# One-core transformer block: row maxima carried to the query stacks by DMA, fourteen masks per batch on ScalarE, both norms on GpSimd, new orders

## The chip, the cores and the metric

The kernel runs on one core of one Trainium2 chip. The metric is device time in microseconds (us) of one execution. Engines: PE is TensorE (its weight loads are listed as PEld), DVE is VectorE, ACT is ScalarE, POOL is GpSimd, SP is SyncE, which here only issues DMAs. "Banks" are PSUM banks.

## The reference

Sixteen sequences ("batches") of 250 tokens with 128 features each. Three stages, each over all batches; cut to what matters:

```python
# 1. token stage, per batch: x (128, 250)
emb   = x.T @ w_emb.T + b_emb                               # 250 x 256
gates = softmax(relu(emb @ w1.T + b1) @ w2.T + b2)          # hidden width 512
y     = emb + emb * gates
h     = (y - mean(y)) * rsqrt(var(y) + 1e-5) * gamma + beta

# 2. latent attention, 16 heads of 16, causal, on layernorm(h)
c_kv   = x @ W_dkv.T                                        # 250 x 128
q      = x @ W_dq.T @ W_uq.T ; q_lat = q . k_eff            # per head
p      = softmax(causal(q_lat . c_kv / sqrt(16)))
h      = h + (p @ c_kv) . v_eff

# 3. feed-forward on layernorm(h), 256 -> 1024 -> 256
# both products use values rounded to 8-bit integers, with ONE scale
# for the whole tensor (its absolute maximum), so every batch must be ready
h = h + qlinear(gelu(qlinear(layernorm(h), w1, b1)), w2, b2)
```

## The kernel before

Stages 1 and 2 are one software pipeline over the 16 batches, function `attention` (L144 on). The quantised feed-forward follows as `feed_forward`; it starts when the last batch's second norm is known, and the change leaves it alone.

**Order.** Nothing is scheduled by a planner at run time. Each engine has its own program, written as calls of small helpers in three tables: `fill` (the first batches), `step(p0, p1, ...)`, repeated, in which each argument is a batch at another depth of the pipeline, and `drain`. Engines meet through semaphores alone (`wait(eng, sem, value)`), and each engine takes its own list strictly in order; so does the queue of SP.

**A batch, along its path.** PE `hidden`, `logit` and `embedding_rows` (fp32 matmuls); ACT `hidden` (relu) and `gate` (exponentials); DVE `gate_max`, `gated`, `gated_moments`, `centred`, `normalise` write the rows of `h2`. POOL `inverse_root` (L443 on: power -0.5 and a product) gives scale and shift. ACT `norm1` (L611) writes `n1`, PE `norm_t` turns it, ACT `norm_t` copies it out. PE `queries`, `latent`, `keys` follow; ACT `first_part`, DVE `split`, ACT `second_part`, POOL `third_part` cut queries and keys into three bf16 parts.

**Stacks.** `stacked` (L343 on) issues 12 DMAs per batch on SP's queue (128 KB each); they lay the parts into `q_stack` and `k_stack` (three buffers, by batch modulo 3): rows 0 to 95 hold six products of parts, so that one bf16 matmul of 96 rows gives a head's scores nearly at fp32 precision. PE `scores(b, g)` (L1434 on) makes four heads' raw scores into `ps_s`; DVE `maxima(b, g)` (L1034 on) adds the causal mask and reduces each row's maximum.

**The maxima's way back.** Two "pairs" of eight heads each. DVE `minus_maxima(b, pair)` writes the negated maximum as two bf16 parts into `neg_max` (L1052, L1055). PE `maxima_t` (L1446 on) turns that block, two transposes per pair, into a free corner of `ps_t`. DVE `max_row` (L1063) copies 16 rows by 250 out into the first head's columns of `q_stack`, rows 96 to 111, and `max_rows` (L1069) spreads them over the seven other heads of the pair. Matching rows of `k_stack` hold zeros and ones (`picks`, L903 to L910) so that each head sees its own two rows. PE `shifted(b, first, heads)` (L1452 on) then makes scores minus maximum, transposed, with 112 contraction rows:

```python
if masked_there:
    pe.wait_ge(s_mask, masks_laid(b, h))
else:
    wait(pe, s_exp, b.n * HEADS + h - 1)
```

**The mask.** For an even head, PE adds the causal mask by a third matmul of the identity and `diagonal` (L1473). For odd heads of batches 2 to 12 ACT lays it beforehand: `mask(b, h)` (L580 on) copies `diagonal` into the head's bank of `ps_t` (L584; two banks, by the head's parity), and the two matmuls add to it. ACT `exponentials` (L577) writes `probs`, two buffers of four heads, and PE `attend`, `attended_rows` and DVE `attention_rows` (L1078, L1081) finish the attention; POOL `residual` (L461) adds it to `h2`; DVE `residual_moments`, POOL `inverse_root`, ACT `norm2` (L624), DVE `norm2_range` prepare stage 3.

A "step" below is the time from one batch's pass through a point of the pipeline to the next one's, once it is full.

## Time and profile before

| | us |
|---|---|
| median of 3 runs (501.73 to 504.26) | 503.51 |
| the profiled execution, its own time | 503.9 |
| its span, first to last instruction | 502.0 |
| granted clock of TensorE, mean | 0.976 |

| engine | busy, us | share of the span | instructions |
|---|---|---|---|
| PE | 454.3 | 90% | 3782 |
| PEld | 362.5 | 72% | 3782 |
| DVE | 440.1 | 88% | 1784 |
| ACT | 366.2 | 73% | 750 |
| POOL | 114.8 | 23% | 163 |

The shares are means over the pipeline (until about 410 us) and the feed-forward, which have different limits; what the change can be worth has to be read from the pipeline alone. The ends of matmuls are modelled and overlap, so a PE that is busy all the time may still have room between its starts.

### The profile page before, as it was taken

To read this page: it belongs to the slowest core of one execution; us is meant where nothing else is said; L and a number is where in the kernel's file an instruction comes from. 1 tells how busy PE (TensorE), PEld (TensorE's weight loads), DVE (VectorE), ACT (ScalarE), POOL (GpSimd) and SP (SyncE) were. 2 spreads that over 40 slices of the span, in tenths; PEclk is the share of its full clock that TensorE was granted. 3 is DMA by queue.
4 is the path that set the end of the run, shared out by engine and by line. 5 is a ranking of instruction groups with operands and counts; after the bars stand their busy time and mean duration, and the time that the engine had idled before them with its cause. 6 is when DMAs were issued, how large, how long until landed. Compare 5 with 4: busy or idle time off the path is not lost. (4 is left out here: it accounts for less than half of the span.)

```text
span 502.0 us, 11966 instructions
## 1 busy us (share of the span) xinstructions
PE 454.3 (90%) x3782; PEld 362.5 (72%) x3782; DVE 440.1 (88%) x1784; ACT 366.2 (73%) x750; POOL 114.8 (23%) x163
## 2 busy tenths in 40 slices
PE   5988799999999999999999999999898838883997
PEld 5766588888878787888878787888676624331996
DVE  3768999999999999999999999999998656999675
ACT  1244677698888888898878889887866645995980
POOL 4012212222223222223313122222221127300000
PEclk9999999999999999999999999999999967997899
DMA  8809557093744738191845547273672000000244
GB/s 234 295 4 123 89 71 95 21 109 48 81 75 55 90 40 110 19 126 37 93 58 72 79 51 97 31 115 50 92 102 27 2 1 1 1 0 1 81 124 124
DMA packets 38899, 36.68 MB, mean 73 GB/s; under 512 B 4243, under 2 KB 38326, under 8 KB 38838
## 3 DMA queue, kind: packets, MB, share of 16 engines
q1 hardware_dynamic: 37862, 34.87, 46.1%
q10 hardware_dynamic: 976, 1.05, 0.7%
q8 instruction: 32, 0.52, 0.5%
q14 instruction: 29, 0.24, 0.3%
HBM read 6.65 MB, written 4.10 MB: 21 GB/s over the span
## 5 line engine op out<-in xcount | busy, mean ns | idle before, releaser
L577 ACT ACTIVATE probs<-ps_t 125x375 f32<-125x375 f32 x256 | 116.3, 484 | 30.2 <-PE ps_t L1473 19.4
L1044 DVE CUSTOM_DVE_ANT_0 masked<-ps_s,causal 125x250 bf16<-125x250 f32 x256 | 91.3, 414 | 0.0
L449 POOL TENSOR_TENSOR rstd<-var_eps,minus_half 125x2 f32<-125x2 f32 x48 | 34.6, 720 | 196.7 <-DVE var_eps L1024 71.2
L1468 PE MATMUL ps_t<-q_stack,k_stack 112*125 112x250 bf16 x256 | 70.2, 280 | 2.5 <-ACT probs L577 1.3
L1380 PE MATMUL bank_a<-w_sb,hid_t 128*125 128x256 f32 x256 | 61.0, 382 | 1.4 <-ACT hid_t L559 1.4
L1040 DVE CUSTOM_DVE_ANT_0 masked<-ps_s,causal 125x125 bf16<-125x125 f32 x256 | 58.4, 285 | 4.4 <-PE ps_s L1443 2.8
L1470 PE MATMUL ps_t<-q_stack,k_stack 112*125 112x125 bf16 x256 | 55.2, 218 | 0.0
L465 POOL TENSOR_TENSOR parts<-rest,parts 128x500 bf16<-128x500 f32 x32 | 35.3, 1104 | 83.0 <-ACT parts L608 83.0
L1486 PE MATMUL ps_y<-probs,values 125*32 125x250 f32 (+1 forms) x1024 | 53.2, 327 | 0.8 <-ACT probs L577 0.5
L1380 PEld LDWEIGHTS bank_a<-w_sb,hid_t 128*125 128x125 f32 x256 | 45.8, 188 | 8.4 <-ACT hid_t L559 2.6
L1442 PE MATMUL ps_s<-k_stack,q_stack 96*125 96x125 bf16 x256 | 47.3, 225 | 4.7 <-DVE score_max L1044 2.2
L1443 PE MATMUL ps_s<-k_stack,q_stack 96*125 96x250 bf16 x256 | 48.9, 272 | 0.0
L1473 PE MATMUL ps_t<-diagonal,ident_bf 125*125 125x250 bf16 x168 | 45.7, 272 | 0.0
L584 ACT ACTIVATE ps_t<-diagonal 125x375 f32<-125x375 bf16 x88 | 43.1, 490 | 2.4
L1468 PEld LDWEIGHTS ps_t<-q_stack,k_stack 112*125 112x125 bf16 x256 | 34.9, 136 | 12.5 <-issue 9.8
L1442 PEld LDWEIGHTS ps_s<-k_stack,q_stack 96*125 96x125 bf16 x256 | 34.1, 137 | 12.2 <-DVE score_max L1044 7.1
L2051 ACT ACTIVATE gelu<-ps_h,bias,columns 128x1000 f32<-128x1000 f32 x32 | 35.1, 1192 | 8.2 <-PE ps_h L2194 8.1
L1486 PEld LDWEIGHTS ps_y<-probs,values 125*32 125x32 f32 x1024 | 26.8, 108 | 18.6 <-issue 1.0
L1470 PEld LDWEIGHTS ps_t<-q_stack,k_stack 112*125 112x125 bf16 x256 | 35.1, 137 | 5.4
L1353 PE MATMUL bank_a<-x_sb,w_hx 128*128 128x250 f32 x128 | 35.5, 405 | 3.2 <-DVE rest L1031 2.4
L2103 DVE TENSOR_REDUCE g_absmax<-gelu 128x1 f32<-128x2000 f32 (+1 forms) x17 | 34.9, 2103 | 3.8 <-ACT gelu L2051 3.8
L559 ACT ACTIVATE hid_t<-bank_a,b_h 128x250 f32<-128x250 f32 x64 | 26.5, 469 | 13.9 <-PE bank_a L1353 13.8
(170 smaller groups left out, 1027.1 us busy)
## 6 DMA issues: line engine op xcount, KB each, us to landing
q_stack<-parts SPq DMA_DIRECT2D x96, 128.0 KB, 4.2
k_stack<-parts SPq DMA_DIRECT2D x96, 128.0 KB, 5.3
out<-h SPq DMA_DIRECT2D x16, 224.0 KB
n_rows<-f_w_t SPq DMA_DIRECT2D x2, 1024.0 KB, 9.4
x_sb<-x SPq DMA_DIRECT2D x2, 750.0 KB, 10.4
n_rows<-w_t ACTq DMA_DIRECT2D x1, 512.0 KB, 3.4
w_sb<-w_t SPq DMA_DIRECT2D x1, 512.0 KB
out<-h SPq DMA_DIRECT2D x16, 26.0 KB
```

What stands on the lines that cost most here:

```text
L577: act.activation(probs[g % 2][:, :, j, :], ps_t[0:TT, h % 2, 0:3 * TT], ACT.Exp, scale=HEAD_DIM ** -0.5).then_inc(s_exp, 1)
L584: act.activation(ps_t[0:TT, h % 2, 0:3 * TT], diagonal[:, :, :].rearrange("p a n -> p (a n)"), ACT.Copy).then_inc(s_mask, 1)
L1040: dve.tensor_tensor_reduce(masked[:, j, 0:TT], ps_s[0:TT, 0, j * TT:(j + 1) * TT], causal[:, TT:SEQ], 1.0, LOWEST, ALU.add, ALU.max, score ...
L1044: dve.tensor_tensor_reduce(masked[:, j, TT:], ps_s[0:TT, 1 + j // 2, j % 2 * SEQ:(j % 2 + 1) * SEQ], causal[:, :], 1.0, LOWEST, ALU.add, A ...
L1353: mm = pe.matmul(hid_bank[pair][:, k * SEQ:(k + 1) * SEQ], w_hx[:, h * P:(h + 1) * P], x_sb[:, b.n, :], start=True, stop=True)
L1380: mm = pe.matmul(logit_bank[0:TT, t * DIM:(t + 1) * DIM], hid_t[:, c, t * TT:(t + 1) * TT], w2_sb[:, c, :], start=(t == 0 and c == 0), sto ...
L1442: pe.matmul(ps_s[0:TT, 0, j * TT:(j + 1) * TT], q[:, 0:TT], k[:, 0:TT], start=True, stop=True)
L1443: mm = pe.matmul(ps_s[0:TT, 1 + j // 2, j % 2 * SEQ:(j % 2 + 1) * SEQ], q[:, TT:SEQ], k[:, 0:SEQ], start=True, stop=True)
L1468: pe.matmul(ps_t[0:TT, h % 2, TT:3 * TT], k[:, 0:TT], q[:, 0:SEQ], start=not masked_there, stop=False, skip_group_check=True)
L1470: mm = pe.matmul(ps_t[0:TT, h % 2, 0:TT], k[:, TT:SEQ], q[:, TT:SEQ], start=False, stop=masked_there, skip_group_check=True)
L1473: mm = pe.matmul(ps_t[0:TT, h % 2, 0:SEQ], ident_bf[0:TT, 0:TT], diagonal[:, 0:2, :], start=False, stop=True, skip_group_check=True)
L1486: mm = pe.matmul(ps_y[SLOT * j:SLOT * (j + 1), col + t * TT:col + SEQ], values[b.parity][:, t, h, :], p, start=(t == 0), stop=(t == TILES ...
```

## The change

**Maxima by DMA.** `neg_max` is now 128 partitions by 2 pairs by 128 columns, ordered (part, head, tile). `maxima_t`, `max_row`, `max_rows` and `picks` are gone. On SP's queue `turned_maxima` issues a transposing DMA of the pair's 128 x 128 block into `max_t`, and `max_rows` a second DMA that lays its 32 lines as two rows (96 and 97) over the pair's eight heads; `shifted` now contracts 98 rows and waits for that DMA. The rows of `k_stack` that meet them are all ones, set once by three memsets on POOL.

```diff
+            def turned_maxima(b, pair):
+                wait(sp, s_neg_max[pair], b.n + 1)
+                wait(sp, s_max_rows[pair], 16 * b.n)
+                sp.dma_start_transpose(max_t[:, pair, :], neg_max[:, pair, :]).then_inc(s_max_t[pair], 16)
+            def max_rows(b, pair):
+                wait(sp, s_shift_mm, (b.n - STACKS + 1) * HEADS)
+                wait(sp, s_max_t[pair], 16 * (b.n + 1))
+                heads = q_stack[b.third][MAX_ROW:MAX_ROW + 2, pair * MAX_HEADS:(pair + 1) * MAX_HEADS, :, :]
+                sp.dma_start(heads.rearrange("p h t n -> p (h t) n"), max_t[0:MAX_ROWS, pair, :])\
+                    .then_inc(s_max_rows[pair], 16)
...
+            for i in range(STACKS):
+                wait(pool, s_pick, i)
+                pool.memset(k_stack[i][MAX_ROW:MAX_ROW + 2, :, :, :].bitcast(F32), TWO_ONES).then_inc(s_pick, 1)
...
-            def maxima_t(b, pair):
-                wait(pe, s_neg_max, 2 * b.n + pair + 1)
-                for t in range(TILES):
-                    mm = pe.transpose(max_t_all[:, t, 0:TT], neg_max[:, pair, t, :], ident_bf[0:TT, 0:TT])
-                mm.then_inc(s_max_t, 1)
...
-                rows = MAX_ROW + MAX_ROWS
+                rows = MAX_ROW + 2
                 for h in range(first, first + heads):
-                    wait(pe, s_max_rows, 2 * b.n + h // MAX_HEADS + 1)
+                    wait(pe, s_max_rows[h // MAX_HEADS], 16 * (b.n + 1))
```

**Masks.** ACT lays the mask for 14 of the 16 heads (not heads 6 and 14) of batches 2 to 12; for the rest PE's third matmul stays.

```diff
+LAID_HEADS = (0, 1, 2, 3, 4, 5, 7, 8, 9, 10, 11, 12, 13, 15)
...
-            return h % 2 == 1 and b.n in LAID
+            return h in LAID_HEADS and b.n in LAID
```

**Norms.** `norm1` and `norm2` move from ACT to POOL, two instructions per batch each.

```diff
+            def norm1(b):
+                wait(pool, s_n1t_mm, b.n)
+                wait(pool, s_shift[1], b.n + 1)
+                for t in range(TILES):
+                    pool.tensor_scalar(n1[:, t, :], h2[:, 2 * b.n + t, :], rstd[:, 1, t:t + 1],
+                                       shift[:, 1, t:t + 1], ALU.mult, ALU.add).then_inc(s_n1, 1)
```

**Room and buffers.** The features `x_sb` lie in the place of the rows that `h2` takes later (`slots`), which makes room for two sets of `parts` and three of `probs` instead of two.

```diff
-        x_sb = sb("x_sb", [P, BATCHES, SEQ])
+        x_sb = slots[:, :, 0, 0:SEQ]
...
-                    wait(act, s_pv, b.n * GROUPS + g - 1)
+                    wait(act, s_pv, b.n * GROUPS + g - 2)
...
-                wait(act, s_stack[(b.n - 1) % STACKS], 16 * STACK_DMAS * ((b.n - 1) // STACKS + 1))
+                wait(act, s_stack[(b.n - 2) % STACKS], 16 * STACK_DMAS * ((b.n - 2) // STACKS + 1))
```

**Orders.** All tables are rewritten, with seven batch arguments per step instead of six and ten steps instead of nine; some banks are exchanged (`latent_bank` is `ps_y`, `row_bank` is `ps_y` and bank 0). Of SP's and PE's new step:

```diff
+            def step(p0, p1, p2, p3, p4, p5, p6):
+                max_rows(p3, 1)
+                stacked(p1, 0, 0, s_part1)
+                turned_maxima(p2, 0)
+                stacked(p1, 1, 0, s_part1)
+                max_rows(p2, 0)
...
+                turned_maxima(p2, 1)
```

SP's queue over one step, in the middle of the pipeline (`parts` to stacks, with the semaphores that each row waits for). Before:

```order
L350 DMA q_stack<-parts 16x8x512 [waits s_part1_0,s_shift_mm]
L350 DMA q_stack<-parts 16x8x512 x2
L350 DMA q_stack<-parts 16x8x512 [waits s_part2_0,s_shift_mm]
L350 DMA q_stack<-parts 16x8x512
L350 DMA q_stack<-parts 16x8x512 [waits s_part3_0,s_shift_mm]
L350 DMA k_stack<-parts 16x8x512 [waits s_part1_1,s_shift_mm]
```

With the change:

```order
L371 DMA q_stack<-max_t 2x16x128 [waits s_max_t1,s_shift_mm]
L357 DMA q_stack<-parts 16x8x512 [waits s_part1_0,s_shift_mm]
L357 DMA q_stack<-parts 16x8x512 x2
L364 DMA_TRANSPOSE max_t<-neg_max 128x128 [waits s_max_rows0,s_neg_max0]
L357 DMA k_stack<-parts 16x8x512 [waits s_part1_1,s_shift_mm]
L357 DMA k_stack<-parts 16x8x512 x2
L371 DMA q_stack<-max_t 2x16x128 [waits s_max_t0,s_shift_mm]
L357 DMA q_stack<-parts 16x8x512 [waits s_part2_0,s_shift_mm]
```

Four transfers per step join the twelve; for pair 0 three stack DMAs of the keys stand between the turning one and the laying one, for pair 1 none does.

DVE around the negated maxima (L1052 before, L1053 with the change), the place where a pair's maxima leave the engine. Before:

```order
L1044 ISA score_max 125x1
L1063 COPY q_stack<-ps_t 16x250 [waits s_max_t]
L985 SCALAR_TENSOR_TENSOR y_gated<-gate_exp,gate_sum,bank_a 125x256 [waits s_gate_exp,s_h1,s_emb_tok]
L985 SCALAR_TENSOR_TENSOR y_gated<-gate_exp,gate_sum,bank_a 125x256 [waits s_gate_exp]
L989 SCALAR_TENSOR_TENSOR eps_sum<-gate_sum 125x2
L1069 COPY q_stack<-q_stack 16x7x250 [waits s_max_row]
```

With the change, from pair 1's negated maxima on:

```order
L1053 TENSOR_SCALAR neg_max<-score_max 125x2x8
L1056 SCALAR_TENSOR_TENSOR neg_max<-score_max,neg_max 125x2x8
L1083 TENSOR_REDUCE n_absmax<-n_rows 125x1
L966 TENSOR_REDUCE gate_neg<-bank_a 125x2
L972 BN_STATS bn<-h 125x6 x2
L975 BN_AGGR mv<-bn 125x2 x2
L1077 TENSOR_SCALAR neg_mean<-mv 125x2
```

The two copies per pair are gone from DVE's list, and nothing on DVE waits for the turned maxima any more.

ACT, the exponentials (L577, L642) and the masks (L584, L649) of heads 6 to 11. Before:

```order
L577 ACTIVATE probs<-ps_t 125x3x125 x2
L584 ACTIVATE ps_t<-diagonal 125x375
L591 ACTIVATE n_t<-bank_a 128x500
L567 ACTIVATE gate_exp,gate_sum<-bank_a,gate_neg 125x256 x2
L577 ACTIVATE probs<-ps_t 125x3x125 x2
L584 ACTIVATE ps_t<-diagonal 125x375
```

With the change:

```order
L642 ACTIVATE probs<-ps_t 125x3x125
L649 ACTIVATE ps_t<-diagonal 125x375
L632 ACTIVATE gate_exp,gate_sum<-bank_a,gate_neg 125x256 x2
L668 ACTIVATE parts<-bank_a 128x4x125
L642 ACTIVATE probs<-ps_t 125x3x125
L649 ACTIVATE ps_t<-diagonal 125x375
L662 ACTIVATE c_t<-ps_y 128x250
```

One mask follows each exponential instead of every second one, and the rows of the norms (L615, L624) are gone.

## Rows read from the trace of the kernel before

**Rows 1.** Stretches: length, then busy us (x instructions) of PE, PEld, DVE, ACT, POOL; clock, DMA share, GB/s

```profile
40.00:117.10 77.10, 72.25 (x590) 59.69 (x589) 71.55 (x333) 55.32 (x119) 18.69 (x23) 1.00 0.63 78
117.10:322.80 205.70, 203.46 (x1823) 167.98 (x1821) 197.51 (x935) 176.31 (x415) 53.47 (x72) 1.00 0.57 71
322.80:410.40 87.60, 76.25 (x784) 60.13 (x782) 76.90 (x380) 61.68 (x144) 21.30 (x29) 0.98 0.39 56
```

**Rows 2.** One line's instructions in 100 to 330 us: count, durations, first and last start

```profile
L591 ACT ACTIVATE n_t<-bank_a x10: 579/588/588, 117.1 to 322.8; 128x500 f32<-128x500 f32 x10
```

**Rows 3.** Groups by line, 117.1 to 322.8: count, busy us, mean ns, idle before

```profile
L584 ACT ACTIVATE ps_t<-diagonal 125x375 f32<-125x375 bf16 x72 | 35.2, 490 | 2.0
...
L1069 DVE COPY q_stack<-q_stack 16x1750 bf16<-16x1750 bf16 x18 | 19.8, 1100 | 0.6
...
L624 ACT ACTIVATE n_rows<-h,shift,rstd 125x256 f32<-125x256 f32 x18 | 9.9, 615 | 0.0
L615 ACT ACTIVATE n<-h,shift,rstd 125x256 f32<-125x256 f32 x18 | 9.8, 592 | 1.6 <-POOL shift L454 1.4
...
L1063 DVE COPY q_stack<-ps_t 16x250 bf16<-16x250 bf16 x18 | 5.3, 297 | 2.1 <-PE ps_t L1450 1.7
```

**Rows 4.** Instructions in order of time, PE: start us, duration us, line, count

```profile
228.49 1.94 PE L1380 MATMUL bank_a<-w_sb,hid_t 128*125 128x256 f32 x8
...
230.49 0.59 PE L1393 MATMUL bank_a<-ident,n 125*128 125x125 f32 x4
...
231.08 0.27 PE L1473 MATMUL ps_t<-diagonal,ident_bf 125*125 125x250 bf16 x1
231.19 0.27 PE L1468 MATMUL ps_t<-q_stack,k_stack 112*125 112x250 bf16 x1
...
231.36 0.22 PE L1442 MATMUL ps_s<-k_stack,q_stack 96*125 96x125 bf16 x1
...
232.02 1.86 PE L1410 MATMUL bank_a<-n_t,w_q 128*128 128x250 f32 x8
...
236.03 0.84 PE L1486 MATMUL ps_y<-probs,values 125*32 125x250 f32 x16
```

**Rows 5.** Waits, 117.1 to 322.8: total us, times, longest

```profile
PEld ps_s L1442 <- DVE score_max L1044: 4.3, 13, 0.5
```

**Rows 6.** Instructions in order of time, ACT

```profile
214.69 0.86 ACT L577 ACTIVATE probs<-ps_t 125x375 f32<-125x375 f32 x2
215.58 0.49 ACT L584 ACTIVATE ps_t<-diagonal 125x375 f32<-125x375 bf16 x1
216.00 0.57 ACT L641 ACTIVATE y_t<-ps_y 128x500 f32<-128x500 f32 x1
```

**Rows 7.** POOL and DVE in order of time, one residual beside one copy

```profile
249.79 1.27 POOL L461 TENSOR_TENSOR h<-y_attn,h 125x512 f32<-125x512 f32 x1
249.81 1.80 DVE L1069 COPY q_stack<-q_stack 16x1750 bf16<-16x1750 bf16 x1
```

**Rows 8.** POOL: groups by line over the span, and its first root in order of time

```profile
L2033 POOL TENSOR_SCALAR n_rows<-n_rows,columns 125x1024 int16<-125x1024 f32 x6 | 6.9, 1145 | 7.0 <-DVE n_rows L2089 6.6
...
26.57 0.81 POOL L449 TENSOR_TENSOR rstd<-var_eps,minus_half 125x2 f32<-125x2 f32 x1 [20.23 <-DVE var_eps L997]
```

**Rows 9.** Instructions in order of time, DVE: one group of maxima to the negated ones

```profile
232.57 0.28 DVE L1040 CUSTOM_DVE_ANT_0 masked<-ps_s,causal 125x125 bf16<-125x125 f32 x1
...
234.88 0.18 DVE L1052 TENSOR_SCALAR neg_max<-score_max 125x16 bf16<-125x16 f32 x1
...
235.18 0.67 DVE L1031 TENSOR_TENSOR rest<-bank_a,parts 128x500 f32<-128x500 f32 x1
```

**Rows 10.** The stack DMAs on SP's queue: ns to issue one (min/median/max), us to landing

```profile
L350 SPq DMA_DIRECT2D q_stack<-parts x96: 547/592/1138, 36.2 to 375.3; - x96
...
DMA to landing us min/median/max: 3.2/4.8/7.8
```

**Rows 11.** DMA queue, 117.1 to 322.8: packets, MB, share of 16 engines

```profile
q1 hardware_dynamic: 15552, 14.16, 55.7%
```

More of the change, by code:

```diff
@@ L59 @@
 MAX_HEADS = 2 * GH
[L60 removed]
+MAX_ROWS = 2 * MAX_HEADS * TILES
 STACKS = 3
@@ L520, in drain @@
                 inverse_root(b[15], 2)
-            schedule(fill, step, range(6, 15), drain)
+                norm2(b[15])
+            schedule(fill, step, range(6, 16), drain)
         @block.scalar
@@ L1481, in attend @@
                 col = g % 2 * SEQ
+                group = probs[(b.n * GROUPS + g) % 3]
                 for t in range(TILES):
@@ L1662, in step @@
                 value_rows(p3)
[L1663 to L1666 removed]
+                scores(p4, 3)
+                shifted(p4, 0, 2)
+                attend(p5, 3)
+                pe.wait_ge(s_hid[0], 2 * (p1.n + 1))
                 logit(p1, 0)
[L1668 removed]
+                shifted(p4, 2, 2)
+                logit(p1, 1)
```

1129 lines of the change are left out of this document (459 added, 670 removed).

## Prediction

> **What bounds the kernel now.** I read the stretches first: between 117.1 and 322.8 us the pipeline is full, PE is busy 203.5 of 205.7 us, DVE 197.5, ACT 176.3, POOL 53.5 [rows 1]. One line that runs once per batch starts ten times there, first at 117.1 and last at 322.8 [rows 2]: nine steps of 22.86 us. Per step that is 21.95 of DVE, 19.6 of ACT, 5.9 of POOL. PE's 22.6 is not the same kind of number: its records overlap. In order of time a diagonal matmul is recorded as 0.27 but the next one starts 0.11 later (231.08 to 231.19), and a whole head without it takes 0.17 (231.19 to 231.36) [rows 4]. The waits then say which way PE and DVE are coupled: PE stands for the maxima of the group before (4.3 us in 13 waits, 0.5 per step) [rows 5]. So PE and DVE hold each other at 22.86, PE a little more, and ACT has 14% to spare. The stretch before (40 to 117.1) has DVE at 93% and the one after (to 410.4) at 88% [rows 1].
>
> **The change, part by part, per full step.**
> *Copies on DVE.* 18 copies of 297 ns and 18 of 1100 ns go, 5.3 + 19.8 us over nine steps: 2.79 per step [rows 3]. DVE falls to 19.16. Of the 1.10 a part is not work: beside a residual on POOL that began 0.02 us earlier one copy took 1.80 [rows 7].
> *PE.* Six diagonal matmuls at 0.11 are 0.66; four transposes per step are not shown one by one, between 0.06 (half a diagonal's columns) and 0.15 each (four fp32 turns took 0.59) [rows 4]; I take 0.09. Sum 1.0. PE alone would thus give 21.86.
> *ACT.* Four norm instructions go, (9.9 + 9.8)/9 = 2.19. Six masks come: recorded 0.49, but the next instruction starts 0.42 after (215.58 to 216.00) [rows 3, 6]. And a mask waits for the exponential just ahead, so six exponentials that today start behind another at 0.38 will cost 0.51 (two in a row and the wait for them: 214.69 to 215.58, 0.89) [rows 6]. 19.6 - 2.19 + 2.52 + 0.78 = 20.7. It is the busiest engine by its own count then, and still under 21.86.
> *POOL.* Four instructions of 256 columns: a quarter of a 1024-column one is 0.29, ACT's own duration 0.61 [rows 8, 3]; I take 0.4. POOL goes to some 7.5 of 21.5; the 14 us to spare hide it. On the batch's path they replace two ACT instructions of 0.6, so nothing is gained or lost. The Trainium skill speaks against this move: its page "SBUF — State Buffer", section "Who interferes with whom", says a DVE instruction with two SBUF inputs and a POOL instruction that reads SBUF exclude each other for the whole instruction. The 1.80 of rows 7 agrees for a copy; no row shows it for two inputs. By that rule `centred` and `normalise` could wait four times 0.4; DVE would be at 20.8, which changes neither the longest engine nor the sum. Three memsets of 2048 columns come ahead of POOL's first root, 1.1 ns per column [rows 8], 2.3 us each, 7 in all; POOL waits 20.2 us for that root today, which hides them.
> *Two DMAs per pair.* This is the only part with no row of its own. On SP's queue one DMA takes 0.59 us to issue, so twelve are 7.1 and sixteen 9.5 of 21.5: the queue holds. What counts is the way of a pair, X: from the negated maxima to the landing of the laid rows. Nearest rows: a 128 KB stack DMA lands 3.2 us after its issue at best, 4.8 in the median, 7.8 at worst [rows 10]. Two in series are 6.4 or 9.6. Ours carry 32 and 8 KB, but stand in queues that are busy 56% of the time [rows 11], pair 0 behind three stack DMAs. I take 7.2, nearer the best. A packet took 0.118 us here (0.557 x 16 x 205.7 / 15552) and a stack DMA has 144 of them, 9 per engine [rows 11], so by that rule X grows by 0.8.
>
> Does X fit? After the scores of a batch's second group DVE needs 2.3 for the maxima and 0.3 for the negated ones [rows 9]. `shifted(b, 0)` waits for X. From there to the second group of the next batch PE's new order holds: two `logit` and the bias (2.00 + 1.78), `queries` as long as a `logit` (1.78), `latent` half of it (0.89), one `attend` (0.84), three turns of four (0.5 each, recorded 0.59), two groups of scores (0.66 each, 231.36 to 232.02) and nine heads with one diagonal (1.64) [rows 4]: 11.75. The ring is 2.6 + X + 11.75 = 14.35 + X. At X = 7.2 it is 21.55, at 8.5 it is the 22.86 of today.
>
> *The step, then:* PE's 21.86, less some of the 0.5 that it loses to DVE, which now has 2.8 to spare; the ring's 21.55 below. I take **21.5**, 1.36 less, 12.2 us over nine steps.
>
> *Before and after.* 14 of the 32 pairs of copies lie outside the full stretch, at most 14 x 1.4 = 20 us of DVE, half before and half after. Before 117.1 DVE is at 93%: I take 4 of those 10, since the deeper order must also fill one more stage; bounds 0 and 8. After 322.8 the last batch's two pairs pay X in the open, 6.4 to 9.6 against two transposes and two copies, about 1.7 (2 x 0.15, 0.3, 1.1), so 5 to 8 lost, of which the exponentials of the batch ahead cover some, and up to 8 of DVE is gained: 0, between -6 and +5.
> *At nothing:* the features' new place, the third `probs` and the second `parts` remove waits of which none is among the long ones; the exchanged banks move no work.
>
> Sum: 503.9 (the profiled execution's own time, 0.4 above the median of 503.51) - 12.2 - 4 = 487.7, against the median **487**.
>
> **Rivals.**
> 1. *The maxima come late (slower).* Place: between DVE's negated maxima and `shifted(b, 0)`. If both DMAs take the median, X = 9.6 and the ring is 23.95: 9 x 1.09 = 9.8 more, the tail 3 more, the 4 before the full stretch gained: 512. It decides from X = 8.5 on. For it: pair 0 has the keys' three DMAs ahead of it in the queue, and 0.65 us more per DMA than I take suffice. Against: both transfers are small, and the best landing of a far larger one is 3.2 [rows 10].
> 2. *ACT becomes the bound.* With a mask between every two exponentials, ACT and PE hand each head back and forth, and at 20.7 of 21.5 ACT has no room to catch up what it waits. A step of 22.2 gives 6 instead of 12.2: 494. For it: ACT's waits for PE are already spread over its list.
> 3. *Everything closes up.* ACT's 20.7 is reached, X is at its best (ring 20.75): 9 x 2.16 = 19.4, 8 before, 2 after: 474. Against: three engines would have to run at 93% and more together; today's best is DVE's 96% with PE waiting for it.
> 4. *Nothing moves.* PE's starts stay where they are because other waits fill in for those removed; 503.5, within 0.5%. Against: DVE loses 2.8 per step where it is at 96%.
>
> **How the numbers follow.** Forecast 0.45; rival 1 0.17; rival 2 0.15; rival 3 0.12; rival 4 0.09; 0.02 for something slower that I don't name. A measurement of this kernel can tell about 0.5% (2.5 us) from no change. Faster by more than that: 0.45 + 0.15 + 0.12 = 0.72. Same: 0.09. Slower: 0.19. The forecast's own range, with the bounds of the fill and of the tail, is 478 to 497. The range for 8 in 10 goes from 470, below rival 3, to 507, which takes in rivals 2 and 4 and leaves out most of rival 1.
>
> **What would show it.** The once-per-batch line's starts 21.5 apart; DVE near 89% in the full stretch, ACT near 96%, PE's records near 98%. No copies to the query stacks; 32 transposing and 32 laying DMAs with issue to landing of 3 to 4 us each. `shifted` waiting for its laid rows only now and then. The forecast is wrong if PE's longest waits in the full stretch are for the laid rows (rival 1), if its waits are for masks and ACT is never idle (rival 2), or if the step is right but the time before 117 us or after the last scores eats it.

## The result and the profile after

The changed kernel is slower: median 508.25 us of 4 runs (507.6 to 509.41) against 502.62 us of 4 runs of the kernel before beside them, ratio 1.0113 with a 95% interval of [1.0073, 1.0153]. The forecast was 487, its range ended at 507. Ratios, here and below, leave out disturbed runs (slower as a whole, at a lower granted clock), medians do not, and no time is taken from the profile of `lay_first`, which fell on such a run.

The same stretches as in [rows 1], now cut at the once-per-batch line (L656, before L591), columns as there:

```profile
40.00:116.20 76.20, 70.05 (x537) 57.35 (x536) 60.72 (x299) 48.80 (x106) 22.45 (x31) 0.98 0.61 82
116.20:317.40 201.20, 195.79 (x1730) 161.17 (x1730) 189.82 (x895) 180.02 (x432) 73.34 (x106) 1.00 0.55 76
317.40:413.50 96.10, 81.03 (x801) 63.62 (x799) 74.31 (x388) 60.86 (x144) 33.00 (x49) 0.95 0.40 54
```

That line's ten starts, as in [rows 2]:

```profile
L656 ACT ACTIVATE n_t<-bank_a x10: 580/582/587, 116.2 to 317.4; 128x500 f32<-128x500 f32 x10
```

Nine steps of 22.36 us instead of 22.86. So the change does gain in the full stretch, 0.5 per step of the 1.36 forecast. Where the rest went shows a count by first heads, the start of a batch's first exponential (L577 before, L642 after) in the two profiled executions:

| stretch | before, us | changed, us | difference | forecast |
|---|---|---|---|---|
| start to first head of batch 0 | 65.9 | 67.8 | +1.9 | |
| batch 0 to batch 3 | 62.0 | 65.3 | +3.3 | -4 with the row above |
| batch 3 to batch 12 | 206.7 | 201.0 | -5.7 | -12.2 |
| batch 12 to batch 15 | 55.5 | 59.6 | +4.1 | |
| batch 15 to the last maximum of norm 2 | 22.1 | 21.2 | -0.9 | 0 with the row above |
| feed-forward, to the end of VectorE's last instruction | 87.1 | 88.0 | +0.9 | 0 |
| whole | 499.3 | 502.9 | +3.6 | -16.2 |

The first row holds the start of the first scores, which moves from run to run (49.0 to 53.7 us over all profiles); from these scores to the first head it is 14.5 and 16.1. The feed-forward, which is the same code in all runs, takes 86.3 to 88.6 in the other profiles, so its 0.9 says nothing.

The groups that the sum spoke of, in the full stretch (form as in [rows 3]):

```profile
L649 ACT ACTIVATE ps_t<-diagonal 125x375 f32<-125x375 bf16 x126 | 59.9, 488 | 2.9
...
L1012 DVE SCALAR_TENSOR_TENSOR h<-y_gated,rstd,beta_row 125x256 f32<-125x256 f32 x18 | 19.1, 1102 | 0.0
...
L511 POOL TENSOR_SCALAR n_rows<-h,rstd,shift 125x256 f32<-125x256 f32 x18 | 10.0, 564 | 0.9 <-POOL shift L495 0.2
L502 POOL TENSOR_SCALAR n<-h,rstd,shift 125x256 f32<-125x256 f32 x18 | 9.8, 555 | 1.6 <-POOL shift L495 1.6
...
L997 DVE TENSOR_TENSOR var_eps<-mv,eps_sum 125x2 f32<-125x2 f32 x9 | 7.1, 786 | 0.3
```

The masks came out as priced (0.49 each). ScalarE is at 180.0 / 9 = 20.0 us per step, not 20.7. A norm on GpSimd takes 0.56, not 0.4. And `normalise` (L1012), 0.48 before, now takes 1.10: VectorE is at 21.1 us per step, not at the 19.16 that its list without the copies would need. TensorE's waits in the full stretch (as in [rows 5]):

```profile
PE bank_a L1287 <- DVE rest L1030: 3.0, 8, 0.4
PE ps_t L1396 <- DMA q_stack<-max_t: 1.9, 4, 0.8
PE ps_s L1376 <- DVE score_max L1044: 0.4, 1, 0.4
```

Instead of the maxima it now waits for the keys' remainder ahead of `hidden` (L1287), in eight of nine steps, and four times for the laid rows. One step in order of time, from the negated maxima of one batch's pair 0, first SP's queue and then TensorE:

```profile
237.32 1.12 SPq L364 DMA_TRANSPOSE max_t<-neg_max  x1
238.54 1.83 SPq L357 DMA_DIRECT2D k_stack<-parts  x3
240.47 0.66 SPq L371 DMA_DIRECT2D q_stack<-max_t  x1
241.23 1.83 SPq L357 DMA_DIRECT2D q_stack<-parts  x3
244.51 1.83 SPq L357 DMA_DIRECT2D k_stack<-parts  x3
```

```profile
229.53 0.22 PE L1376 MATMUL ps_s<-k_stack,q_stack 96*125 96x125 bf16 x1
...
233.61 0.22 PE L1376 MATMUL ps_s<-k_stack,q_stack 96*125 96x125 bf16 x1
...
244.66 0.27 PE L1396 MATMUL ps_t<-q_stack,k_stack 98*125 98x250 bf16 x1
...
251.49 0.22 PE L1376 MATMUL ps_s<-k_stack,q_stack 96*125 96x125 bf16 x1
```

The negated maxima end at 237.29, between the second and the third of TensorE's rows. So a step is four pieces: first scores to second scores 4.08, to the negated maxima 3.68, to the first head X = 7.37, to the next batch's first scores 6.83. Over batches 4 to 11 the first, second and fourth repeat to 0.05; X is 7.37 in its best steps and 7.6 to 8.4 in the others, in which TensorE waits for the laid rows. A transposing DMA costs SP 1.12 to issue, twice a plain one [rows 10].

The same batch in the kernel before, whose second scores are the 231.36 of [rows 4]; the first row ends its negated maxima, the second is its first head, the third the next batch's first scores:

```profile
235.09 0.18 DVE L1055 SCALAR_TENSOR_TENSOR neg_max<-score_max,neg_max 125x16 bf16<-125x16 f32 x1
...
241.41 0.27 PE L1468 MATMUL ps_t<-q_stack,k_stack 112*125 112x250 bf16 x1
...
249.60 0.27 PE L1442 MATMUL ps_s<-k_stack,q_stack 96*125 96x125 bf16 x1
```

There the pieces are 4.0 to 4.4, 3.9 to 4.5, 6.1 and 8.2 to 8.4 over batches 4 to 11. So X grew by 1.3 to 2.3, and that takes back most of what the other pieces gained. The updates of the DMAs' semaphores in the trace tell what X consists of. Pair 0's laying DMA, behind three stack DMAs, lands 3.8 to 4.2 after its issue, pair 1's, with none ahead, 1.9 to 2.0. From batch 3 to 14 every first head starts within 0.2 of the landing of pair 0's rows, also in the best steps.

### The profile page after: what moved, and what is told of

Same layout as the page of the kernel before. It is cut to its first block and busy times, and to the rows that moved or that the text cites. A ratio compares the mean times of both kernels' runs of the same rounds, so it can differ in the third digit from the quotient of the medians.

```text
span 505.6 us, 11763 instructions
## 1 busy us (share of the span) xinstructions
PE 449.9 (89%) x3652; PEld 357.3 (71%) x3652; DVE 419.6 (83%) x1717; ACT 360.6 (71%) x752; POOL 154.4 (31%) x227
## 5 line engine op out<-in xcount | busy, mean ns | idle before, releaser
L642 ACT ACTIVATE probs<-ps_t 125x375 f32<-125x375 f32 x256 | 116.6, 481 | 51.4 <-PE ps_t L1401 33.3
L649 ACT ACTIVATE ps_t<-diagonal 125x375 f32<-125x375 bf16 x154 | 73.2, 489 | 3.4
L1396 PE MATMUL ps_t<-q_stack,k_stack 98*125 98x250 bf16 x256 | 66.8, 280 | 7.6 <-DMA q_stack<-max_t 4.7
L1398 PE MATMUL ps_t<-q_stack,k_stack 98*125 98x125 bf16 x256 | 53.5, 218 | 0.0
L1377 PE MATMUL ps_s<-k_stack,q_stack 96*125 96x250 bf16 x256 | 50.0, 276 | 0.0
L1396 PEld LDWEIGHTS ps_t<-q_stack,k_stack 98*125 98x125 bf16 x256 | 35.2, 137 | 17.3 <-DMA q_stack<-max_t 6.8
L1376 PEld LDWEIGHTS ps_s<-k_stack,q_stack 96*125 96x125 bf16 x256 | 35.0, 139 | 12.2 <-DVE score_max L1044 6.3
L1398 PEld LDWEIGHTS ps_t<-q_stack,k_stack 98*125 98x125 bf16 x256 | 35.7, 139 | 6.7 <-issue 0.2
L1287 PE MATMUL bank_a<-h,w_hx 128*128 128x250 f32 x128 | 35.1, 405 | 5.7 <-DVE rest L1030 3.3
L1377 PEld LDWEIGHTS ps_s<-k_stack,q_stack 96*125 96x125 bf16 x256 | 35.5, 139 | 0.9
L624 ACT ACTIVATE hid_t<-bank_a,b_h 128x250 f32<-128x250 f32 x64 | 26.1, 467 | 13.6 <-PE bank_a L1287 13.6
```

The source lines that it names most:

```text
L642: act.activation(probs[(b.n * GROUPS + g) % 3][:, :, j, :], ps_t[0:TT, h % 2, 0:3 * TT], ACT.Exp, scale=HEAD_DIM ** -0.5).then_inc(s_exp, 1)
L649: act.activation(ps_t[0:TT, h % 2, 0:3 * TT], diagonal[:, :, :].rearrange("p a n -> p (a n)"), ACT.Copy).then_inc(s_mask, 1)
L1376: pe.matmul(ps_s[0:TT, 0, j * TT:(j + 1) * TT], q[:, 0, :], k[:, 0, :], start=True, stop=True)
L1377: mm = pe.matmul(ps_s[0:TT, 1 + j // 2, j % 2 * SEQ:(j % 2 + 1) * SEQ], q[:, 1, :], k, start=True, stop=True)
L1396: pe.matmul(ps_t[0:TT, h % 2, TT:3 * TT], k[:, 0, :], q, start=not masked_there, stop=False, skip_group_check=True)
L1398: mm = pe.matmul(ps_t[0:TT, h % 2, 0:TT], k[:, 1, :], q[:, 1, :], start=False, stop=masked_there, skip_group_check=True)
```

## Experiments

"Step" is the time from batch 3's first head to batch 12's in one profile, divided by nine (kernel before 22.96, changed 22.33). Profiles with the same step tables differ by up to 0.12 (changed, `fill_queries`, `warm`, `rows_twice`: 22.27 to 22.39; `hid_pool`, `hid_pool_warm`: 22.29 and 22.17). Ratios are to the kernel before on the same chip.

| run | step, us | median, us | ratio, 95% interval |
|---|---|---|---|
| changed kernel | 22.33 | 508.25 | 1.0113 [1.0073, 1.0153] |
| pool_order | 22.38 | 509.24 | 1.0106 [1.0073, 1.0138] |
| norms_act | 22.88 | 511.96 | 1.0179 [1.0114, 1.0244] |
| dma_alone | 22.64 | 507.58 | 1.0086 [1.0053, 1.0118] |
| odd_masks | 22.70 | 509.46 | 1.0109 [1.0077, 1.0141] |
| fill_queries | 22.27 | 508.78 | 1.0096 [1.0064, 1.0128] |
| pe_order | 23.91 | 528.52 | 1.0467 [1.0411, 1.0523] |
| pe_pool | 23.32 | 521.36 | 1.0347 [1.0309, 1.0384] |
| lay_first | | 526.88 | 1.0351 [1.0307, 1.0395] |
| hid_late | 22.32 | 509.05 | 1.0114 [1.0061, 1.0167] |
| hid_pool | 22.29 | 507.03 | 1.0071 [1.0037, 1.0105] |
| warm | 22.31 | 505.74 | 1.0038 [1.0017, 1.0059] |
| hid_pool_warm | 22.17 | 504.94 | 1.0029 [0.9999, 1.0059] |
| res_first | 22.28 | 506.96 | 1.0050 [1.0023, 1.0078] |
| attend_first | 22.05 | 505.89 | 1.0037 [1.0007, 1.0067] |
| attend_centred | 21.91 | 505.14 | 1.0000 [0.9969, 1.0032] |
| rings_all | 21.95 | 503.83 | 1.0003 [0.9985, 1.0020] |
| rings_all16 | 22.00 | 504.01 | 1.0013 [0.9991, 1.0035] |
| rows_twice | 22.39 | 512.35 | 1.0181 [1.0147, 1.0215] |

### Does VectorE's lost time cost anything?

`pool_order`, GpSimd's step:

```diff
+                residual(p4)
+                inverse_root(p5, 2)
+                norm2(p5)
                 third_part(p1, 0)
                 inverse_root(p0, 0)
-                inverse_root(p5, 2)
-                norm2(p5)
-                residual(p4)
                 third_part(p1, 1)
```

> Only GpSimd's step is put in another order: the attention residual, the second inverse root and norm 2 now come ahead of the queries' third part, where VectorE runs instructions that read PSUM, instead of behind the first root, where VectorE runs normalise (two inputs from SBUF). Theory S (sharing: VectorE gave back most of the removed copies because its instructions with two SBUF inputs stand still while GpSimd reads SBUF): normalise falls from 1.10 us to 0.5 to 0.8 each, VectorE from 21.1 to about 20.2 us per step, the step from 22.36 to 21.7 to 22.0, the whole to 502 to 505 us. Theory R (ring: the laid maxima, X = 8.4 us, hold the step): normalise falls just as much, the step stays within 0.15 of 22.36 and the whole at 507 to 509. Theory P (TensorE's own list and ScalarE hold the step): the same as R, with TensorE's waits for the remainder of the queries and keys gone and others in their place.

`normalise` in the stretch from batch 3's first head to batch 12's, this run:

```profile
L1012 DVE SCALAR_TENSOR_TENSOR h<-y_gated,rstd,beta_row 125x256 f32<-125x256 f32 x19 | 10.0, 564 | 0.0
```

The changed kernel over the same stretch:

```profile
L1012 DVE SCALAR_TENSOR_TENSOR h<-y_gated,rstd,beta_row 125x256 f32<-125x256 f32 x18 | 19.7, 1132 | 0.0
```

VectorE's sum falls from 190.6 to 180.9 us and the step does not move (22.38), nor does the whole. Theory S falls: the time is really lost to GpSimd's reads, and it is not what holds the step. TensorE's two waits are there unchanged.

### Which part gives what?

`norms_act` moves both norms' instructions from GpSimd's tables to ScalarE's; `odd_masks` changes one line; `dma_alone` does both.

```diff
-LAID_HEADS = (0, 1, 2, 3, 4, 5, 7, 8, 9, 10, 11, 12, 13, 15)
+LAID_HEADS = (1, 3, 5, 7, 9, 11, 13, 15)
...
                 hidden(p0, 0)
+                norm2(p6)
...
                 value_rows(p2)
+                norm1(p1)
...
```

> Both norms go back from GpSimd to ScalarE, all else as changed (14 masks, maxima by DMA). Theory S: normalise falls from 1.10 us to 0.7 to 0.9 (the residual and the third parts still share the port), VectorE to 20.3 to 20.7 us per step; but ScalarE, now 20.0, gets 2.2 more, 22.2 per step, and becomes the bound: step 22.4 to 22.9, whole 508 to 513. If ScalarE's waits hide in it, and the norms on GpSimd were what costs: step 21.9, whole 504. Theory R: step 22.4 to 22.6, whole 508 to 510.

> Norms back on ScalarE and masks on ScalarE for the eight odd heads alone, as before; of the change there remain the maxima by DMA, the buffers, the banks and the new orders. TensorE gets six mask matmuls back, 0.66 us per step; ScalarE is at about 19.2. Theory S: VectorE at 20.3 to 20.7; TensorE, whose starts need about 21.4 with the six, is the bound with few waits: step 22.0 to 22.3, whole 503 to 507, thus the 14 masks and the norms on GpSimd bring nothing together. Theory R: the six matmuls lie in the ring, step 22.36 + 0.66 = 23.0, whole 512 to 515.

> The changed kernel with masks on ScalarE for the eight odd heads alone; norms stay on GpSimd. ScalarE falls from 20.0 to about 17 us per step, TensorE gets six mask matmuls back (0.66 us). Theory P (TensorE is the bound): the step rises by 0.3 to 0.66, to 22.65 to 23.0 (the run with norms on ScalarE and odd masks had 22.64), the whole 510 to 514. Theory A (ScalarE, one mask between any two exponentials, hands TensorE its heads late): step 22.0 to 22.3, whole 504 to 508.

Maxima by DMA with buffers, banks and orders: 22.96 to 22.64. Norms on GpSimd on top of that: 22.70, nothing. Masks on top of that without the norms moved: 22.88, worse, since ScalarE is then full:

```profile
130.60:336.50 205.90, 197.76 (x1731) 160.69 (x1730) 182.52 (x903) 194.62 (x470) 55.03 (x73) 1.00 0.54 74
```

ScalarE 194.6 of 205.9 us is 21.6 per step. Both together 22.33. So the norms only pay because they make room for the masks, and six mask matmuls off TensorE bring 0.37 of the 0.66 that they take. `dma_alone` missed its expectation (22.64 instead of 22.0 to 22.3, and not the 23.0 of the rival either). All three runs stay 0.9 to 1.8% above the kernel before: taking back masks or norms does not take back the loss outside the full stretch.

### TensorE's two waits and SP's queue

`pe_order` moves two things; `lay_first` has the first alone, `hid_late` the second, `hid_pool` is `hid_late` with `pool_order`, `pe_pool` is `pe_order` with it.

```diff
                 turned_maxima(p2, 0)
+                max_rows(p2, 0)
                 stacked(p1, 1, 0, s_part1)
-                max_rows(p2, 0)
...
+                pe.wait_ge(s_yt, 2 * p5.n + 1)
+                attend(p5, 2)
                 pe.wait_ge(s_rest[1], p1.n - 1)
                 hidden(p1, 0)
                 shifted(p5, 14, 2)
-                pe.wait_ge(s_yt, 2 * p5.n + 1)
-                attend(p5, 2)
```

> The changed kernel with two moves in the step tables that take aim at TensorE's two waits per step: the second half of a batch's hidden product stands behind one attend (0.84 us of work) and so no longer waits for the remainder of the keys (0.65 us per step), and SP lays pair 0's maxima ahead of the three DMAs of the keys' first part (1.8 us earlier; 0.36 per step of waiting for laid rows). Theory P (TensorE's starts need 21.4 to 21.5 us per step and these two waits are the rest of the 22.35): both waits go, step 21.6 to 21.9, the whole 502 to 505. Theory S2 (VectorE, at 21.1 us because of the shared SBUF reads, comes next): the waits change place, TensorE now waits for maxima or for gated rows, step 22.0 to 22.3. Theory R (the ring of the laid rows alone): the step falls by the 1.8 of the earlier laying as far as TensorE's 21.5 allows, even with the hidden product's wait still there.

> The same two moves, and GpSimd's order of the run before this one, which took VectorE from 21.1 to 20.1 us per step and by itself left the step at 22.38. Theory P: like the run with the two moves alone, step 21.6 to 21.9, within 0.15 of it. Theory S2 (with TensorE's waits gone the shared reads decide): at least 0.25 per step shorter than the two moves alone, 21.5 to 21.7; the whole 500 to 503.

Both waits went, as meant, and the kernel became 4.7% slower than before. TensorE's waits in `pe_order` between the same two first heads, and SP's queue in a step:

```profile
PE ps_s L1376 <- DMA k_stack<-parts: 12.3, 8, 2.4
PE ps_s L1376 <- DVE score_max L1044: 1.7, 9, 0.2
```

```profile
243.76 1.12 SPq L364 DMA_TRANSPOSE max_t<-neg_max  x1
246.10 0.66 SPq L371 DMA_DIRECT2D q_stack<-max_t  x1
246.86 1.86 SPq L357 DMA_DIRECT2D k_stack<-parts  x3
248.82 2.84 SPq L357 DMA_DIRECT2D q_stack<-parts  x3
251.75 1.83 SPq L357 DMA_DIRECT2D k_stack<-parts  x3
```

SP stands from 244.9 to 246.1 for the turned maxima with the key stacks of the next batch behind it; they are issued 3.1 us after the turning DMA instead of 1.2, and the batch's first scores wait for them, 1.5 us in the mean of eight steps. `pe_pool` is 0.6 per step quicker than `pe_order`, which is theory S2's number; with the stacks as the bound it says little of the kernel at issue. Which of the two moves did the harm, the single runs say:

> The other of the two moves alone: SP lays pair 0's maxima ahead of the three DMAs of the next batch's key parts, and stands for the turned maxima with these DMAs behind it. Theory Q: the keys' stacks land 1.8 to 2.5 us later and TensorE waits for them ahead of a batch's first scores; step 23.3 to 24, the whole 517 to 528, although the laid rows themselves come earlier. Theory P (the hidden product's move was what hurt): step 22.0 to 22.4, whole 505 to 509.

> Of the two moves that went together in an earlier run only TensorE's own: the second half of a batch's hidden product stands behind one attend. SP's queue is as changed. Theory P (TensorE's starts plus two waits are the step): the wait for the keys' remainder (0.65 us per step) goes, the step is 21.7 to 21.9 and the whole 502 to 505. Theory Q (a ring through SP's queue: scores, negated maxima, turned and laid rows, then the next batch's key stacks behind them in the same queue, which in the two-move run grew from 22.0 to 24.6 us, sits just under the step of the changed kernel too): TensorE now waits for the stacks or the laid rows instead, the step stays at 22.1 to 22.4 and the whole at 507 to 509.

`lay_first` alone is nearly as bad (ratio 1.0351), `hid_late` alone is at 22.32. Laying earlier therefore is wrong although the rows themselves come earlier: in the changed kernel the three stack DMAs fill just the time that SP would stand. And taking away the wait for `hidden` moved it elsewhere, `hid_late` between the same first heads:

```profile
PE ps_t L1396 <- DMA q_stack<-max_t: 3.0, 5, 1.0
PE ps_s L1376 <- DVE score_max L1044: 1.6, 9, 0.2
```

> The hidden product moved, and GpSimd's order in which VectorE's two-input instructions no longer run beside its reads (VectorE 20.1 instead of 21.1 us per step; by itself worth nothing). Theory S2 (what the shared port costs is covered by TensorE's wait and shows once that is gone): at least 0.25 per step shorter than the hidden product's move alone, 21.4 to 21.6, whole 500 to 503. Theory P: within 0.15 of it. Theory Q: step 22.1 to 22.4 in both.

With VectorE freed as well the step is 22.29. Theory P, as I had put it, falls too. The wait for the keys' remainder and the wait for the third maxima are two places of one VectorE list (gated, moments, remainder, centred, third maxima) that follows the negated maxima; whoever takes the first away meets the second 3 us later.

### The ring

```diff
-                gate_max(p0)
                 residual_moments(p5)
+                gate_max(p0)
...
-                shifted(p4, 0, 2)
                 attend(p5, 3)
+                shifted(p4, 0, 2)
...
-                centred(p1)
                 maxima(p3, 2)
+                centred(p1)
                 normalise(p1)
```

The first is `res_first` (on the changed kernel), the second `attend_first` (on `hid_pool`), second and third together `attend_centred`; `rings_all` has all three and the matmuls of the next section.

> The changed kernel with one line of VectorE's step moved: the residual's moments (0.9 us) stand ahead of the gate's maximum, which waits for TensorE's logits, instead of behind it, so that they fill that wait and the first maxima of a batch follow its scores sooner. Ring theory: first scores to second scores falls from 4.08 to 3.2 to 3.6, and the step by as much, to 21.5 to 21.9; the whole 500 to 504. Theory P (TensorE's list and ScalarE hold the step): the step stays at 22.2 to 22.4, another wait takes its place, the whole 507 to 509.

> The kernel with the hidden product late and GpSimd's order (22.29), and in TensorE's step the last attend of a batch (0.84 us) ahead of the next batch's first heads instead of behind them: it covers the wait for the laid rows, so the DMAs' path becomes 0.84 shorter, VectorE's path does not. Ring theory: no wait for laid rows is left, the step falls by 0.25 to 0.35, to the 22.0 of VectorE's path. Theory P: the step stays within 0.1 of 22.29. If the laid rows alone held the step: 21.5 to 21.7.

> The same, and on VectorE centred (0.95 us for its two) behind the third maxima instead of ahead of them, which shortens the other path too. Ring theory: 22.0 less up to 0.9, until TensorE's own starts (21.4 to 21.5) hold it: step 21.5 to 21.8, the whole 499 to 503. Theory P: 22.2 to 22.4, the whole 505 to 508.

> All of them: the residual's moments first, attend first, centred late, the hidden product late, GpSimd's order, and the unused matmuls in fill and drain. Ring theory: TensorE's starts are then the bound, step 21.4 to 21.6, fill and drain as in the run with the unused matmuls, whole 496 to 500, under the kernel before. Theory P: step 22.2, whole 504 to 506.

`res_first`: a miss for the ring theory. First to second scores stays at 4.08, the step at 22.28. TensorE's rows between these two scores run without a gap in the changed kernel (queries, latent, two heads, four turns): this piece is TensorE's own list, not VectorE's wait.

`attend_first`: 22.05, as the ring of two paths says and neither of its rivals, but not without waits for laid rows: three are left, 1.5 us in all (`hid_pool` 2.9 in five), beside nine of 0.2 for the third maxima. `attend_centred`: 21.91, the right direction, short of 21.5 to 21.8; the nine waits for the maxima are gone. The two runs lie 0.14 apart, hardly more than profiles of one table; the waits tell them apart, and the 0.38 from `hid_pool` to the second is clear. Its stretch shows what holds it:

```profile
128.80:326.00 197.20, 193.98 (x1713) 160.62 (x1712) 181.52 (x896) 179.23 (x433) 74.85 (x110) 1.00 0.53 77
```

TensorE's records fill 98.4%. Its pieces are now 4.08, 3.68, 7.66 at the least and 6.24: 21.66 when nothing waits, and 0.25 of waits for late rows and stacks on top. That is TensorE's list, and 0.2 more than the 21.4 to 21.5 I had counted. `rings_all` does no more for the step (21.95 instead of the 21.4 to 21.6 expected) and ends level with the kernel before, not under it: a miss.

> The kernel with all orders changed and the unused matmuls (21.95 us per step, 503.8), and ScalarE now lays the masks of all 16 heads: two matmuls of 0.11 less on TensorE per step, two masks (0.42 from start to start) more on ScalarE, 20.8 of 21.9. If TensorE's own starts hold the step: 21.65 to 21.8, the whole 501 to 503. If ScalarE, one mask behind every exponential, holds it: 21.95 to 22.3, the whole 504 to 507.

```diff
-LAID_HEADS = (0, 1, 2, 3, 4, 5, 7, 8, 9, 10, 11, 12, 13, 15)
+LAID_HEADS = tuple(range(16))
...
-                exponentials(p4, 12, 2)
+                exponentials(p4, 12, 1)
+                mask(p4, 14)
+                exponentials(p4, 13, 1)
...
                 exponentials(p3, 4, 1)
+                mask(p3, 6)
...
```

No gain: 22.00, in the range given for ScalarE. TensorE now waits for ScalarE's masks, nine times 0.2:

```profile
PE ps_t L1402 <- ACT ps_t L649: 1.9, 9, 0.2
PE ps_t L1402 <- DMA q_stack<-max_t: 1.5, 3, 0.7
```

### The clock in fill and drain

The changed kernel by stretches, with the granted clock in the third column from the end:

```profile
40.00:52.00 12.00, 8.80 (x42) 6.67 (x41) 6.74 (x22) 5.26 (x14) 5.01 (x7) 1.00 0.98 100
52.00:56.00 4.00, 4.00 (x19) 3.43 (x17) 2.27 (x16) 1.20 (x1) 0.00 (x0) 0.57 0.00 0
...
355.80:359.40 3.60, 3.60 (x31) 2.57 (x30) 2.39 (x17) 1.49 (x4) 1.98 (x4) 0.53 1.14 120
...
369.00:373.00 4.00, 3.84 (x21) 2.83 (x25) 3.11 (x20) 2.24 (x6) 0.67 (x1) 0.57 1.18 112
```

Three times TensorE runs mostly at its lower level (1.2 GHz). The kernel before has 1.00 at the first place and throughout its drain until 406 us. What stands ahead of the first fall, and what it costs, and last the wait ahead of the second, TensorE in order of time:

```profile
48.33 0.62 PE L1327 MATMUL bank_a<-ident,n 125*128 125x125 f32 x4 [0.92 <-POOL n L502]
49.72 1.08 PE L1334 MATMUL ps_y<-n_t,w_dkv_sb 128*128 128x250 f32 x4 [0.77 <-ACT n_t L656]
51.77 0.24 PE L1376 MATMUL ps_s<-k_stack,q_stack 96*125 96x125 bf16 x1 [0.97 <-DMA q_stack<-parts]
...
52.76 3.22 PE L1344 MATMUL bank_a<-n_t,w_q 128*128 128x250 f32 x8
...
355.29 0.32 PE L1396 MATMUL ps_t<-q_stack,k_stack 98*125 98x250 bf16 x1 [1.65 <-DMA q_stack<-max_t]
```

Three waits close together (a norm on GpSimd is the first), and the eight matmuls of the queries then take 3.22 where they take 1.86 elsewhere. In the kernel before the same eight stand ahead of the first scores and fill most of this gap (0.86 of it is left, and the clock stays up). In the drain it is the first head of batch 13 that waits 1.65 for its laid rows.

`fill_queries` puts them there again:

```diff
-                pe.wait_ge(s_wq, 1)
-                scores(b[0], 0)
                 pe.wait_ge(s_n1t, 2)
                 queries(b[1])
+                pe.wait_ge(s_wq, 1)
+                scores(b[0], 0)
```

> Only TensorE's start is changed: the queries of the second batch come ahead of the first group of scores instead of behind it, so that TensorE works while the first batch's stacks are still landing. Theory C (clock: TensorE stands from 48 to 51.8 us, its clock then falls to the lower level from 52 to 55.6 us, and this is 1.5 to 2 us of the 4 that the fill lost): the granted clock from 50 to 58 us is 1.0, the second group of scores starts at about 53 instead of 55.8 us, the first exponential of batch 3 comes 1.5 to 3 us earlier than 133.1, the whole is 505 to 507. Rival: the fill is held by the landing of the stacks and by VectorE's order; the clock stays up, but batch 3 starts at 133 as before and the whole is 508.

It missed: the clock falls all the same, a little later (0.63 from 52 to 56 us, 0.88 from 56 to 58), since TensorE now stands from 50 to 52 us (busy 0.34 of 2). Batch 3's head came at 131.1, but the first scores had also started 2.3 us earlier in this execution. `warm` fills the gaps instead:

```diff
+            def warm(n, b, h):
+                wait(pe, s_exp, b.n * HEADS + h - 1)
+                for _ in range(n):
+                    pe.matmul(ps_t[:, h % 2, 384:512], ident[:, :], ones[:, :], start=True, stop=True,
+                              skip_group_check=True)
...
                 pe.wait_ge(s_wq, 1)
+                warm(9, b[0], 0)
                 scores(b[0], 0)
...
```

> The changed kernel with some matmuls more on TensorE, into unused columns, whose results nothing reads, at the places where TensorE stands before its clock falls: 24 ahead of the second batch's norm turn, latent product and the first scores, 26 between the heads of batch 13. Theory C (the clock falls at 52 us and at 370 us because TensorE stands there, and this is part of what fill and drain lost): the granted clock is 1.0 from 40 to 404 us, batch 3 starts 1 to 2 us earlier, the drain from batch 12 to 15 is 1 to 1.5 us shorter, the whole 504.5 to 506.5. Rival: waits on transfers and on ScalarE hold fill and drain, a faster TensorE only waits longer: the clock stays up, the whole is 507.5 to 509.

> The same with the unused matmuls at the places in fill and drain where TensorE stands before its clock falls (worth 2.5 us by the medians when alone). If the parts add: 2 to 3 us below the run with the two orders alone, by theory P 499 to 502, which would be level with the kernel before; by theory Q 504 to 506.

The fill in `warm`:

```profile
40.00:52.00 12.00, 11.45 (x73) 10.23 (x73) 6.16 (x19) 4.34 (x13) 4.79 (x7) 1.00 0.93 94
52.00:56.00 4.00, 3.80 (x29) 3.28 (x28) 1.85 (x15) 1.99 (x2) 0.00 (x0) 1.00 0.02 4
```

The clock stays up in fill and drain, and the ratio falls from 1.0113 to 1.0038 (intervals apart; 0.75%, some 3.8 us), with fifty matmuls whose results nothing reads. On top of the two orders it falls from 1.0071 to 1.0029 (intervals overlap), and between `attend_centred` (1.0000) and `rings_all` (1.0003), which adds these matmuls and `res_first`, not at all. Nor did the profile of `warm` show theory C's two other signs: batch 3's head comes at 133.5 (133.1 in the changed kernel), batch 12 to 15 take 60.1 (59.6). What it has is 14.8 instead of 16.1 us from the first scores to the first head. So it is shown that work in the gaps keeps the clock up; what the clock is worth to the whole is not settled, and neither is how much of it belongs to fill and how much to drain.

### The end

The last batch's negated maxima end at 387.96 in the kernel before and at 387.97 in the changed one: up to there, on VectorE, all gains and losses cancel. After that, TensorE's first head before:

```profile
388.23 0.29 PE L1468 MATMUL ps_t<-q_stack,k_stack 112*125 112x250 bf16 x1
...
389.52 0.29 PE L1468 MATMUL ps_t<-q_stack,k_stack 112*125 112x250 bf16 x1 [0.17 <-issue]
```

(389.52 is the last batch's, 388.23 the one ahead.) In the changed kernel, SP and then TensorE:

```profile
388.00 1.10 SPq L364 DMA_TRANSPOSE max_t<-neg_max  x1
390.32 0.66 SPq L371 DMA_DIRECT2D q_stack<-max_t  x1
```

```profile
393.08 0.32 PE L1396 MATMUL ps_t<-q_stack,k_stack 98*125 98x250 bf16 x1
```

1.56 us became 5.11, for pair 1 1.77 became 5.18. Not all of this is the DMAs' way. What stands ahead of pair 0's head on TensorE, and pair 1's head:

```profile
392.31 0.84 PE L1415 MATMUL ps_y<-probs,values 125*32 125x250 f32 x16
...
399.86 0.32 PE L1396 MATMUL ps_t<-q_stack,k_stack 98*125 98x250 bf16 x1 [0.60 <-DMA q_stack<-max_t]
```

Pair 0's head follows batch 14's work without a gap; by the updates of their semaphore in the trace its rows had landed at 392.26, 4.3 after the negated maxima. Only pair 1's head waited, 0.60. Batch 14 is behind: its first head comes at 378.10, in the kernel before at 374.76, though its negated maxima end at 371.01 and 370.93. `rows_twice` lays the last batch's rows a second time behind the first, for both pairs:

```diff
                 max_rows(b[15], 0)
+                wait(sp, s_max_rows[0], 16 * 16)
+                max_rows(b[15], 0)
...
```

> The changed kernel, but SP lays the rows of the last batch twice, the second time when the first has landed, and its heads wait for the second. Nothing is left out, the rows are the same. The way from the negated maxima to the heads grows from 5.1 to about 7.8 us for both pairs of that one batch. If that way lies in the open at the end: the last norm comes 2.0 to 3.5 us later than 414.8 less what the starts of the two runs differ, the whole 510 to 512. If the heads of the batch ahead cover it: less than 1 us later, the whole 508 to 509.

```profile
396.03 0.32 PE L1400 MATMUL ps_t<-q_stack,k_stack 98*125 98x250 bf16 x1 [1.09 <-DMA q_stack<-max_t]
```

The second laying added 1.16 and 1.04 us, not 2.7: with nothing else in the queue it lands 1.9 after its issue, and 0.8 of that was spare at pair 0's head. From the negated maxima to the last maximum of norm 2 took 27.9 instead of 26.9, from pair 1's 21.2 instead of 20.2: what comes later at these heads comes later at the end. The kernel before needs 24.2 from the same point, so the end lost 2.7, with heads that come 3.4 to 3.6 later. How much of that is the DMAs' way and how much batch 14's delay, no run separates. The whole of that run, 4 us above the changed kernel by the medians, is more than this explains.

## Why the prediction was wrong

**The step (21.5, measured 22.36).** The ring was the right frame and was read too kindly. Its fixed part, put at 14.35, is 4.08 + 3.68 + 6.88 = 14.64, near by luck: scores to negated maxima is 3.68 instead of 2.6, first head to the next second scores 10.96 instead of 11.75. X, put at 7.2, is 7.37 to 8.4, 7.7 in the mean: a turning DMA lands in 2.3 at best, the three stack DMAs behind it hold the laying DMA until 3.2 after the maxima, and that needs 4.2 until the head starts. (With the 0.8 that the prediction set beside the sum and left out of it, X is 8.0 and the ring 22.35; that this is the measured step is again two errors that cancel.) The sentence that failed is "PE's 21.86, less some of the 0.5 that it loses to DVE": I took the larger of two engines' needs as the step and let the waits vanish. They did not, because beside the DMAs' way there is a second one of the same length, VectorE's list to the third maxima, which I had not drawn. `attend_first` and `attend_centred` show both. This is 6.5 us of the miss by the first heads (7.7 by the once-per-batch line).

**Copies on VectorE.** 2.79 per step went and 1.9 came back, because `normalise` and `var_eps` stand while GpSimd reads. The Trainium skill's "SBUF — State Buffer", section "Who interferes with whom", says that a VectorE instruction with two SBUF inputs contends with a GpSimd instruction that reads SBUF; the trace agrees (`normalise` 1.13 beside the reads, 0.56 away from them). I had weighed this with 20.8 instead of 19.16 for VectorE and no effect on the sum. It is 21.1 and has no effect on the sum (`pool_order`).

**Masks and norms.** A ScalarE with room: right, it is at 20.0, under the 20.7 priced. Six matmuls at 0.11 gave 0.37 of 0.66. Norms at 0.56 instead of 0.4, hidden as said. Rival 2 is what `norms_act` and `rings_all16` show, not this kernel.

**The fill (-4, measured +5.2).** "I take 4 of those 10" counted VectorE's copies in a stretch where VectorE was 93% busy. The changed kernel has VectorE at 60.7 of 76.2 us there: the copies went, and the fill got longer. Of the 5.2, 0.3 is the moving start of the first scores; 1.6 lie between these and the first head, about 1.4 of them the queries at the lower clock; 3.3 lie between the heads of batches 0 and 3, 64.5 to 67.6 us in every variant of the changed kernel against 62.0, clock up or not. There TensorE's named waits are 2.0 instead of 0.5 us, VectorE waits 4.2 instead of 1.3 for raw scores, and TensorE has work of later batches that the kernel before does in its drain: 12 matmuls of value rows instead of 8, 24 of the hidden layer instead of 20, 104 of scores instead of 100. So "since the deeper order must also fill one more stage" was the right reason with too small a price. Which row of the new fill table makes the waits I did not find; that stays open.

**The drain (0, measured +3.2).** "5 to 8 against 1.7" was too much: the last batch's way to its heads grew by 3.4 to 3.6, and only part of this is the DMAs'. The loss came earlier, 4.1 from batch 12 to 15, with 1.65 of waiting for laid rows ahead of batch 13's first head and two stretches at the lower clock; how it divides between them is open. The gain that was to pay for it did not come (VectorE busy 74.3 of 96.1 us, 76.9 of 87.6 before).

**Rival 1**, the slow one, is half there: laid rows hold the first heads. But it put its price on X of 8.5 and more; in the full stretch X never reached that, and the step still gained. The kernel is slower because fill and drain lost more than the step gained. In the step, and in part in the drain, a latency was lengthened where an engine's sum was cut; for the fill this is not shown.

No version beats the kernel before. `rings_all` (503.83) is about 1% quicker than the changed kernel, and it and `attend_centred` are level with the kernel before.

## What to carry to other kernels

Between two engines that hand work back and forth, write the step as a ring of dated pieces and look for every path of nearly the same length; removing one wait only shows the next, and a busy sum that falls is worth nothing until the ring is shorter. A hand-over by DMA that replaces two short instructions is free in a full pipeline only where it is hidden: here X went from 6.1 to 7.4 and more. Price fill and drain by themselves: here they lost 8.4 us while the step gained 5.7. A DMA that waits for another DMA on an in-order queue should have independent transfers between the two, and no transfer behind it that somebody waits for (`lay_first`, 3.5%); but these transfers have their price too, 4.1 instead of 1.9 us until the second one lands.
